# Layer norm over all nodes of a four-layer graph network: whole-tensor passes replaced by statistics and scaling tile by tile

**Trace summary.** How to read it: one execution, slowest core, us unless ns; L and a number is a source line. 1 busy time by engine, 2 the same in 40 slices (tenths; PEclk the granted TensorE clock), 3 DMA queues, 4 the chain that set the end, 5 groups by cost and what they waited for, 6 DMA issues and landing times. The chain is left out here.

```text
span 9062.1 us, 179398 instructions
## 1 busy us (share of the span) xinstructions
PE 4683.8 (52%) x60555; PEld 3816.1 (42%) x60555; DVE 5139.2 (57%) x12108; ACT 1224.9 (14%) x2828; POOL 4305.5 (48%) x3974
## 2 busy tenths in 40 slices
PE   0000000488732555476766767766676777445552
PEld 0000000366621444356666556666566665323331
DVE  7996000377754444655665455555455555557767
ACT  0000000122201111111111011111011111122220
POOL 5887777200063555135655055554255552066640
PEclk9999999999955555689999889898889988755555
DMA  0000000000012333155552255551355540133320
GB/s 24 3 1 1 1 1 1 1 0 0 4 26 65 101 101 101 48 167 156 158 157 62 88 147 161 152 150 31 117 154 158 156 120 21 30 94 98 98 75 24
DMA packets 708570, 691.60 MB, mean 76 GB/s; under 512 B 234981, under 2 KB 589355, under 8 KB 708165
## 3 DMA queue, kind: packets, MB, share of 16 engines
q0 software_dynamic: 227328, 446.06, 18.1%
q1 hardware_dynamic: 480846, 240.51, 9.6%
HBM read 766.03 MB, written 77.58 MB: 93 GB/s over the span
## 5 line engine op out<-in xcount | busy, mean ns | idle before, releaser
L1669 POOL DMA_INDIRECT kvring<-kvtab,oth x1776 | 1834.4, 1033 | 1619.5 <-PE ea_psg L1731 923.2
L1069 POOL DMA_INDIRECT e_hg<-htab,oth_d x992 | 991.8, 1000 | 1130.9 <-issue 713.4
L1720 PE MATMUL ea_pss<-ea_qb,ea_kT 128*128 128x128 f32 x7104 | 1198.0, 306 | 0.0
L1720 PEld LDWEIGHTS ea_pss<-ea_qb,ea_kT 128*128 128x128 f32 x7104 | 1113.8, 224 | 32.3
L1790 DVE TENSOR_TENSOR acc<-ea_psg,acc 128x64 f32 x1776 | 399.0, 225 | 1161.3 <-remote 1049.8
L1731 PE MATMUL ea_psg<-ea_mix,kvring 128*64 128x64 f32 x14208 | 581.9, 240 | 887.6 <-DVE ea_mix L1832 877.2
L1731 PEld LDWEIGHTS ea_psg<-ea_mix,kvring 128*64 128x64 f32 x14208 | 522.1, 152 | 984.8 <-issue 691.2
L255 POOL DMA_INDIRECT sb_rec<-srawrec,splacei x392 | 430.9, 1099 | 960.5 <-PEq L56 815.9
L1196 PE MATMUL e_psg<-e_Em,e_hg 128*32 128x32 f32 x15872 | 569.9, 245 | 439.6 <-issue 399.4
L1764 ACT ACTIVATE ea_kT<-ea_pst 128x512 f32<-128x512 f32 x888 | 481.9, 595 | 2201.5 <-remote 1331.3
L1196 PEld LDWEIGHTS e_psg<-e_Em,e_hg 128*32 128x32 f32 x15872 | 439.2, 146 | 622.0 <-issue 524.2
(11 more groups left out here) (506 smaller groups left out, 8250.9 us busy)
## 6 DMA issues: line engine op xcount, KB each, us to landing
ea_qb<-qtab SPq DMA_DIRECT2D x1776, 64.0 KB
qtab<-at_qst SPq DMA_DIRECT2D x75, 512.0 KB, 3.3
kvring<-kvtab,oth POOLq DMA_INDIRECT x1776
e_stack<-ohtab SPq DMA_DIRECT2D x744, 32.0 KB
kvtab<-at_kvst SPq DMA_DIRECT2D x75, 256.0 KB, 2.7
e_hg<-htab,oth_d POOLq DMA_INDIRECT x992
ea_mk<-mtab SPq DMA_DIRECT2D x444, 3.0 KB
htab<-Hd SPq DMA_DIRECT2D x2, 3200.0 KB, 11.6
```

Of the source, the lines that this page charges most:

```text
L1069: pool.indirect_dma_start(out=hg[:, b % RING, u, :], out_offset=None, in_=htab, in_offset=bass.IndirectOffsetOnAxis(ap=oth[:, b * 4 + u:b ...
L1669: pool.indirect_dma_start(out=kv[:, b % R, u, :], out_offset=None, in_=kvtab, in_offset=bass.IndirectOffsetOnAxis(ap=oth[:, b * QB + u:b * ...
L1720: mm = pe.matmul(ps_s[r % 2][:, u, k * 2 * HN:(k + 1) * 2 * HN], kT[:, r % 2, u, k, :], qb[:, r, u, :], start=False, stop=True, skip_group ...
```

**Starting point.**

| what | value |
|---|---|
| time, median of 3 runs | 7309.79 us (7300.85 to 7316.3) |
| span of the profiled execution | 9062.1 us |
| VectorE busy in it | 5139.2 us (57%) |
| TensorE matmul busy | 4683.8 us (52%) |
| GpSimd busy | 4305.5 us (48%) |
| the five calls of `normalise`, as VectorE starts | 3752.0, 7787.4, 8881.0, about 8937, 9012.4 us |

**Computes.**

```python
def _layernorm(x, axis=-1, eps=1e-05):
    m = jnp.mean(x, axis=axis, keepdims=True)
    v = jnp.var(x, axis=axis, keepdims=True)
    return (x - m) / jnp.sqrt(v + eps)

# inside layer 2
    mu = jnp.mean(out, axis=-1, keepdims=True)
    var = jnp.var(out, axis=-1, keepdims=True)
    out = (out - mu) * jax.lax.rsqrt(var + LN_EPS)
    return out * gamma + beta

# the whole
x = _layernorm(x + L0(x)); x = _layernorm(x + L1(x))
x = _layernorm(x + L2(x)); x = _layernorm(x + L3(x))      # output
```

**Modification.**

`normalise` takes mean and variance of each 256-element row with `bn_stats` and `bn_aggr`, one pair for each of the 25 tiles, the second lagging one tile. It adds epsilon to the 25 variances, waits for ScalarE's root, takes the reciprocal, and then does subtraction and multiplication in one `tensor_scalar` for each tile, with mean and reciprocal root as two scalars for each partition. Each phase gets four more semaphores (`stat mv rstd z`) and two small tensors. The operations around the norms stay as they were.

```diff
-def normalise(link, dve, act_ready, act_done, y, out, tmp, mean, rstd, at):
-
-    link(dve.tensor_reduce(mean, y, AX.X, ALU.add))
-    link(dve.tensor_scalar(mean, mean, 1.0 / D, None, ALU.mult))
-    link(dve.tensor_tensor(y, y, by_node(mean), ALU.subtract))
-    link(dve.tensor_tensor(tmp, y, y, ALU.mult))
-    link(dve.tensor_reduce(rstd, tmp, AX.X, ALU.add))
-    dve.tensor_scalar(rstd, rstd, 1.0 / D, LN_EPS, ALU.mult, ALU.add).then_inc(act_ready, 1)
-    dve.wait_ge(act_done, at)
-    link(dve.reciprocal(rstd, rstd))
-    link(dve.tensor_tensor(out, y, by_node(rstd), ALU.mult))
+def normalise(dve, s, y, out, stat, mv, rstd, lap, at):
+
+    for t in range(NT + 1):
+        if t < NT:
+            dve.bn_stats(stat[:, t, :], y[:, t, :]).then_inc(s["stat"], 1)
+        if t >= 1:
+            dve.wait_ge(s["stat"], lap * NT + t)
+            dve.bn_aggr(mv[:, t - 1, :], stat[:, t - 1, :]).then_inc(s["mv"], 1)
+    dve.wait_ge(s["mv"], lap * NT + NT)
+    dve.tensor_scalar(rstd, mv[:, :, 1], LN_EPS, None, ALU.add).then_inc(s["ready"], 1)
+    dve.wait_ge(s["act"], at)
+    dve.reciprocal(rstd, rstd).then_inc(s["rstd"], 1)
+    dve.wait_ge(s["rstd"], lap + 1)
+    for t in range(NT):
+        dve.tensor_scalar(out[:, t, :], y[:, t, :], mv[:, t, 0:1], rstd[:, t:t + 1], ALU.subtract,
+                          ALU.mult).then_inc(s["z"], 1)
+    dve.wait_ge(s["z"], lap * NT + NT)
...
 def add_and_normalise(nc, tag, K, delta, twice, tmp):
...
-    with phase(nc, tag, "chain ready act") as (block, s):
+    with nc.sbuf_tensor(f"{tag}_stat", [P, NT, 6], F32) as stat, nc.sbuf_tensor(f"{tag}_mv", [P, NT, 2], F32) as mv, \
+            phase(nc, tag, "chain ready act stat mv rstd z") as (block, s):
...
-            normalise(link, dve, s["ready"], s["act"], X, X, tmp, st[:, 1, :], st[:, 2, :], 1)
+            normalise(dve, s, X, X, stat, mv, st[:, 2, :], 0, 1)
```

More of the change, by code:

```diff
@@ L2025, in layer0_finish @@
     st, X = K["st"], K["X"][:, :, :]
-    with phase(nc, "l0f", "chain ready act") as (block, s):
+    with nc.sbuf_tensor("l0f_stat", [P, NT, 6], F32) as stat, nc.sbuf_tensor("l0f_mv", [P, NT, 2], F32) as mv, \
+            phase(nc, "l0f", "chain ready act stat mv rstd z") as (block, s):
         @block.vector
@@ L2053, in _ @@
             link(dve.tensor_tensor(X, X, H, ALU.add))
-            normalise(link, dve, s["ready"], s["act"], X, X, tmp, st[:, 1, :], st[:, 2, :], 3)
+            normalise(dve, s, X, X, stat, mv, st[:, 2, :], 0, 3)
         @block.scalar
@@ L2152, in layer2_finish @@
     out = acc[:, :, 0:D]
-    with phase(nc, "l2f", "chain ready act") as (block, s):
+    with nc.sbuf_tensor("l2f_stat", [P, NT, 6], F32) as stat, nc.sbuf_tensor("l2f_mv", [P, NT, 2], F32) as mv, \
+            phase(nc, "l2f", "chain ready act stat mv rstd z") as (block, s):
         @block.vector
@@ L2162, in _ @@
             link(dve.tensor_tensor(H, H, by_feature(K["bias2"][:, :]), ALU.add))
-            normalise(link, dve, s["ready"], s["act"], H, H, tmp, st[:, 1, :], st[:, 2, :], 1)
+            normalise(dve, s, H, H, stat, mv, st[:, 2, :], 0, 1)
             link(dve.tensor_tensor(H, H, by_feature(K["gamma2"][:, :]), ALU.mult))
@@ L2166, in _ @@
             link(dve.tensor_tensor(X, X, H, ALU.add))
-            normalise(link, dve, s["ready"], s["act"], X, X, tmp, st[:, 1, :], st[:, 2, :], 2)
+            normalise(dve, s, X, X, stat, mv, st[:, 2, :], 1, 2)
         @block.scalar
```

**After the run.** The kernel now needs 1.1% less time.

| | kernel before | changed kernel |
|---|---|---|
| time, median (us) | 7307.07 (7300.85 to 7316.3, 4 runs) | 7226.51 (7225.59 to 7227.71, 4 runs) |
| ratio | 1 | 0.989, 95% interval 0.9876 to 0.9904 |
| span of the profiled execution (us) | 9062.1 | 7224.5 |
| VectorE busy (us), instructions | 5139.2, 12108 | 5065.0, 12453 |

The change took 80.6 us off, 1.1%; the interval of the ratio allows 70 to 91 us. The two spans are not comparable as wholes: the profiled execution of the kernel before ran over 1740 us longer than any timed run of it, in phases that the change doesn't touch (its first norm started at 3752 us, that of the changed kernel at 2748 us, with nothing changed ahead of either), while that of the changed kernel agrees with its times.

What follows compares the result with a forecast made beforehand. VectorE was taken to bound the kernel where the change acts; five norms saving 16.0 us each, plus 1 us for semaphores, gave 7310 - 80 + 1 = 7231 us, range 7216 to 7248.

Steps and rivals of the forecast that it cites:

- its starting point: Time of the kernel before from which the forecast subtracts its saving: 7310 us.
- That all of it would reach the end: Five norms: nothing else works beside VectorE but one small ScalarE root, so its saving, 80 us, comes off in full.
- That rows of the same operations elsewhere could be used: Layer 1's rows for the same operations and shapes price a changed norm at 19.3 us, against 35.3 before.
- three passes saved and about 4 us given back in starts: Each norm: three passes over the data, 20.5 us, go; 75 short instructions return about 4, leaving 16.0 us saved.
- a fixed cost of short instructions: Each norm's 75 short VectorE instructions carry a fixed cost, giving back about 4 us of 20.5.
- Semaphores: Sixteen more semaphores to clear may take 1 or 2 us back; the forecast adds 1 us.
- The ways to the other side: Slow supply of added code, ending at about 7323 us, or waiting aggregations, near 7255; slower overall was given 0.02.
- The milder failure: Each aggregation waits out its own statistics pass, 0.42 + 0.17 us a tile: 5 us a norm, ending near 7255 us.

**Why the prediction was right.**

**The main cause.** In each of the five norms VectorE made five passes over 6400 values per partition, 6.82 us each; now it makes 25 pairs of statistics and aggregation (9.99 us with the last aggregation) and 25 scalings (8.17 us). A norm went from 35.28 to 19.01 us in the traces, 16.27 us less; five times that are 81.4 us, and 80.6 us were measured (7307.07 to 7226.51 us, with 70 to 91 us inside the interval). The prediction had 16.0 us a norm and 7231 us, in a range from 7216 to 7248. Of the 4.5 us between 7231 and 7226.51, 2.9 lie in its starting point (7310 us for the kernel before, then measured at 7307.07) and 1.6 in the gain. That the wholes agree to a few us is partly luck, as the gain of one and the same change was 80.6 us in one round of runs and 74 us in another; the agreement of the norms in the trace is not.

**That all of it would reach the end.** The prediction said that each norm is a phase of its own with nothing beside VectorE but a small root, so that whatever is saved comes off in full. The changed kernel's trace has no matmul, no transfer and no GpSimd work in these stretches, and VectorE is busy for 18.7 of 19.1 us. With the statistics by tile but two whole passes for the normalising, a norm was 24.5 us and the kernel gained 61 us against the kernel before on the same chip (7254.14 to 7315.41), where the trace's 10.8 us a norm make 54: the same within the spread.

**That rows of the same operations elsewhere could be used.** The norms inside layer 1 already had 0.08 + 0.31 us for a tile and 0.32 us for a scaling. The changed norms run at 0.39 and 0.323 us. The prediction added up 10.1 us for the statistics, 0.2 us that it doesn't name, 0.85 us up to the first scaling and 8.2 us for the scalings; the trace has 9.99 with the last aggregation, nothing, 0.85 and 8.17.

**How the gain divides.** The prediction spoke of three passes saved and about 4 us given back in starts, which is right as a sum but hides where the gain lies. Statistics by tile alone save 10.8 us of the 16.3 (24.5 us a norm). Scaling by tile alone, behind the old statistics, saves nothing (7312.75 against 7315.41 us, ratio 0.9988 to 1.0007; 36.6 us a norm against 35.3): 25 scalings take 8.17 us together and are dearer than the one pass of 6.83 that they then replace. They gain 5.5 us a norm only once the statistics leave the tensor as it was and the difference pass goes too.

**The starts were seen too simply.** The prediction put the extra of the scalings down to a fixed cost of short instructions on top of the time of their values. But one such operation over all 6400 values takes 3.61 us, about half the 6.82 of a pass with two tensors, and one over 256 values 0.41 us, which makes 0.52 ns a value. So of the 0.323 us from one scaling to the next only 0.13 go to its 256 values; about 0.07 are the start, and 0.06 for each of the two scalars that are read for each partition (25 operations took 5.14 us with two constants, 6.65 with one such scalar, 8.17 with two; writing out of place changed nothing). The sum was right because it was taken from a row of the same form, which already held all of this.

**Semaphores.** The prediction gave back 1 us for sixteen more to clear. From the end of the norm to the next phase it was 0.51 us where that phase begins with a load and 0.50 us where it begins with a matmul, in the kernel before, in the changed kernel with its sixteen more, and with another 48 on top. The term should have been zero; with it left out the forecast would have been 7230 us.

**The ways to the other side.** The prediction feared that about 355 added instructions of straight code might be supplied slowly, 0.26 us each. That didn't occur: the trace counts 345 more VectorE instructions, and the pairs run at 0.39 us as in the loop of layer 1. The milder failure, each aggregation waiting for its own statistics pass, was priced at 5 us a norm. With the aggregation put right behind its own pass and waiting for it, a norm takes 22.32 us against 19.01, 3.3 us more, because the next statistics pass starts 0.10 us behind the start of the aggregation and doesn't wait for its end. The lag of one tile is worth that much.

**What to carry to other kernels.**

Find the same form of instruction elsewhere in the trace and take the distance between two starts, not the duration: a scaling lasts 0.41 us but the next starts after 0.323. The fusion of subtraction and multiplication in tiles of 256 values gained only where it made a whole pass unnecessary (5.5 us a norm, against 1.3 us lost where it didn't); ask what the whole chain reads and writes, and try each half of a change alone. Where one engine works alone in a phase, hand it help: with ten of the 25 tiles scaled by ScalarE while VectorE scaled fifteen, the scaling took 5.22 us in place of 8.17, 12 us for the four norms that had it (medians 7221.65 and 7208.68 us on the same chip).

**What the runs showed of the hardware.**

VectorE's operation with one tensor and two scalars takes 3.61 us for 6400 float32 values per partition, the one with two tensors and the reduction 6.82. Against 0.41 us for 256 values the first makes 0.52 ns a value, the second kind takes 6.82 / 6400 = 1.07 ns. The Trainium skill (VectorE: DVE Perf Modes, the perf-mode tier table) gives that double rate for tensor_scalar on float32 in on-chip memory; the trace agrees, with both scalars read for each partition.

Each scalar read for each partition adds 0.06 us to an operation: 5.14, 6.65 and 8.17 us for 25 operations of 128x256 with none, one and two. With a second tensor and one such scalar 25 operations took 9.99 us, 0.40 us each, near 256 values at the single rate (0.27) plus the same start (0.07) and one scalar (0.06). In tiles of 256 values such scalars cost about as much as the values: 0.12 and 0.13 of the 0.323 us here.

With constants a 128x256 operation follows the one before at (5.14 - 0.29) / 24 = 0.202 us. The same page of the Trainium skill (the section on the TRN2 errata) gives 58 cycles and half a cycle a value at the double rate, which at its 0.96 GHz is an estimate of 0.194 us. The trace is near that; the two scalars read for each partition add 0.12 us that this figure doesn't hold.

An aggregation that waits for its own statistics pass started 0.43 us behind that pass's start; the aggregation of the tile before, whose statistics were there already, started after 0.31 us. A tile took 0.53 us in the one order and 0.39 us in the other.

ScalarE's scaling of 128x256 with scale and bias read for each partition took 0.587 us, but ten of them took 5.02 us, 0.49 us from start to start. Between the root and these no function table was loaded.
